# Normalisation scale in two halves, and a bias moved from the GELU to VectorE, in a two-layer decoder

### Which function is being tuned?

```python
x = x + _L0_attn_ref(_layernorm(x), ...)    # 16 narrow heads, causal; GELU of the heads, then a 512 x 128 product
x = x + _L0_xattn_ref(_layernorm(x), ...)   # cross-attention with a mask
x = x + _L0_ffn_ref(_layernorm(x), ...)     # 128 -> 512 -> GELU -> 128
x = x + _L1_attn_ref(_layernorm(x), ...)    # rotary attention, 16 heads of 64
x = x + _L1_xattn_ref(_layernorm(x), ...)   # cross-attention
x = x + _L1_ffn_ref(_layernorm(x), ...)     # router, 8 experts, top 2

def _layernorm(x, axis=-1, eps=1e-05):
    m = jnp.mean(x, axis=axis, keepdims=True)
    v = jnp.var(x, axis=axis, keepdims=True)
    return (x - m) / jnp.sqrt(v + eps)

# in _L0_attn_ref, V = _split_heads(x @ Wv + bv, H), and behind the softmax
o = jnp.einsum('bhqk,bhkd->bhqd', attn, V)
return x + jax.nn.gelu(o, approximate=False) @ Wf + bf
```

### What was edited?

The scale of the normalisation is made in two parts. The first 16 sequences' (rstd and shift) are made at the end of the stage before, and in setup all 32; the last 16's variance and root are made at the start of a stage and the rest in its third step or so, with a wait ahead of pair 8. In self-attention a VectorE addition puts L0_attn_bv onto v_o_all, and the projection has one GELU per pair of sequences, without a bias. VectorE's loop in the projection is unrolled.

```diff
-def ln_scale_dve(dve, v, ln):
...
+def ln_var(dve, v, var_ready, b0, b1):
+    dve.tensor_scalar(v["vareps"][:, b0:b1], v["moments"][:, b0:b1, 1], EPS, None, ALU.add).then_inc(var_ready, 1)
+def ln_root(act, v, var_ready, count, root_ready, b0, b1):
+    act.wait_ge(var_ready, count)
+    act.activation(v["root"][:, b0:b1], v["vareps"][:, b0:b1], ACT.Sqrt).then_inc(root_ready, 1)
+def ln_scale(dve, v, root_ready, count, chain, b0, b1):
...        (reciprocal, four operations and shift as before, on b0:b1)
@@ setup, vector
+            ln_var(dve, v, var_ready, 0, B)
...
+            ln_scale(dve, v, root_ready, 1, ln_chain, 0, B)
@@ narrow_attention, scalar
-            ln_scale_act(act, v, ln)
+            if cross:
+                ln_root(act, v, var_ready, 1, root_ready, HALF, B)
...
+                    if u == 1 and cross and t == NP + 4:
+                        ln_root(act, v, var_ready, 2, root_ready, 0, HALF)
@@ narrow_attention, vector
-            ln_scale_dve(dve, v, ln)
+            if cross:
+                ln_var(dve, v, var_ready, HALF, B)
...
                 dve.tensor_tensor(v["o_all"][:, n, :, b * S:(b + 1) * S], spreadb[:].rearrange("p (j t) -> p j t", j=NJ),
                                   raw[:, b, :].rearrange("p (j t) -> p j t", j=NJ), ALU.mult).then_inc(norm_done, 1)
+                dve.wait_ge(norm_done, i + 1)
+                o = v["o_all"][:, n, :, b * S:(b + 1) * S]
+                dve.tensor_tensor(o, o, v["L0_attn_bv"][:].unsqueeze(2).to_broadcast([P, NJ, S]), ALU.add)
...
+                    if u == 7 and cross and t == 2:
+                        ln_scale(dve, v, root_ready, 1, ln_chain, HALF, B)
+                    if u == 0 and cross and t == NP + 4:
+                        dve.wait_ge(upd, 5 * HALF // 2)
+                        ln_var(dve, v, var_ready, 0, HALF)
+                    if u == 4 and cross and t == NP + 4:
+                        ln_scale(dve, v, root_ready, 2, ln_next, 0, HALF)
+                    if u == 1 and cross and t == HALF // 2:
+                        dve.wait_ge(ln_chain, LN_OPS)
@@ gelu_projection, scalar
-                    for j in range(NJ):
-                        act.activation(g[:, p, j:j + 1, :], v["o_all"][:, bass.ds(t, 1), j, :], ACT.Gelu,
-                                       bias=v["L0_attn_bv"][:, j:j + 1]).then_inc(g_ready, 1)
+                    act.activation(g[:, p:p + 1], v["o_all"][:, bass.ds(t, 1)], ACT.Gelu).then_inc(g_ready, 1)
             run_steps(act, step, 0)
+            ln_root(act, v, var_ready, 1, root_ready, 0, HALF)
@@ gelu_projection, vector
+                if t == NP - 4:
+                    dve.wait_ge(upd, UPDATES * HALF // 2)
+                    ln_var(dve, v, var_ready, 0, HALF)
...
-            run_steps(dve, step, 0)
+            run_steps(dve, step, 0, peel=NP)
+            ln_scale(dve, v, root_ready, 1, ln_next, 0, HALF)
```

More of the change, by code:

```diff
@@ L77, in run_steps @@
         step(t, t % 2, exists)
-    with eng.Fori(peel // 2, NP // 2) as i:
-        step(i * 2, 0, lambda n: True)
-        step(i * 2 + 1, 1, lambda n: True)
+    if peel < NP:
+        with eng.Fori(peel // 2, NP // 2) as i:
+            step(i * 2, 0, lambda n: True)
+            step(i * 2 + 1, 1, lambda n: True)
     for t in range(NP, NP + depth):
         step(t, t % 2, exists)
-def ln_scale_dve(dve, v, ln):
[L88 to L103, removed]
@@ L106, in ln_scale_act @@
-def ln_scale_act(act, v, ln):
-    act.wait_ge(ln["var_ready"], 1)
-    act.activation(v["root"][:], v["vareps"][:], ACT.Sqrt).then_inc(ln["root_ready"], 1)
+LN_OPS = 6
+HALF = B // 2
+def ln_var(dve, v, var_ready, b0, b1):
[3 more added lines that the diff above has]
+    act.activation(v["root"][:, b0:b1], v["vareps"][:, b0:b1], ACT.Sqrt).then_inc(root_ready, 1)
@@ new lines, in ln_scale @@
+def ln_scale(dve, v, root_ready, count, chain, b0, b1):
+    of = lambda name: v[name][:, b0:b1]
+    dve.wait_ge(root_ready, count)
+    dve.reciprocal(of("rstd0"), of("root")).then_inc(chain, 1)
+    dve.wait_ge(chain, 1)
+    dve.tensor_tensor(of("newton"), of("rstd0"), of("rstd0"), ALU.mult).then_inc(chain, 1)
+    dve.wait_ge(chain, 2)
+    dve.tensor_tensor(of("newton"), of("newton"), of("vareps"), ALU.mult).then_inc(chain, 1)
+    dve.wait_ge(chain, 3)
+    dve.tensor_scalar(of("newton"), of("newton"), -0.5, 1.5, ALU.mult, ALU.add).then_inc(chain, 1)
+    dve.wait_ge(chain, 4)
+    dve.tensor_tensor(of("rstd"), of("rstd0"), of("newton"), ALU.mult).then_inc(chain, 1)
+    dve.wait_ge(chain, 5)
+    dve.scalar_tensor_tensor(of("shift"), v["moments"][:, b0:b1, 0], -1.0, of("rstd"), ALU.mult, ALU.mult).then_inc(chain, 1)
@@ L151, in setup_phase @@
                                                             sem("masks_zero"), sem("masks_ready"))
+        var_ready, root_ready, ln_chain = sem("var_ready"), sem("root_ready"), sem("ln_chain")
         last_zero, row_loaded = sem("last_zero"), sem("row_loaded")
@@ L185, in _ @@
                 act.dma_start(dst, src).then_inc(small_loaded, 16)
+            ln_root(act, v, var_ready, 1, root_ready, 0, B)
         @block.gpsimd
@@ L224, in _ @@
                 dve.bn_aggr(v["moments"][:, b, :], stats[:, b, :]).then_inc(stat_ready, 1)
+            dve.wait_ge(stat_ready, 2 * B)
+            ln_var(dve, v, var_ready, 0, B)
             dve.wait_ge(row_loaded, 16)
@@ L302, in narrow_attention @@
             mask = sb("mask", [P, LANES, 2, 2, S], F32R)
-        ln = {k: sem(k) for k in ["var_ready", "root_ready", "chain"]}
+        var_ready, root_ready, ln_chain, ln_next = sem("var_ready"), sem("root_ready"), sem("ln_chain"), sem("ln_next")
         key_rows, query_rows = sem("key_rows"), sem("query_rows")
@@ L980, in gelu_projection @@
         g_ready, y_ready, upd = sem("g_ready"), sem("y_ready"), sem("upd")
+        var_ready, root_ready, ln_next = sem("var_ready"), sem("root_ready"), sem("ln_next")
         expb, exp_ready = c.enter_context(nc.psum_tensor("wf_exp", [P, 512], F32)), sem("exp_ready")
@@ L1003, in step @@
                     wait(pe, upd, UPDATES * (t - 2) + 1)
-                    pe.wait_ge(g_ready, NJ * (t + 1))
+                    pe.wait_ge(g_ready, t + 1)
                     for b in range(2):
@@ L1116, in _ @@
             run_steps(act, step, 1)
+            ln_root(act, v, var_ready, 2, root_ready, 0, HALF)
         @block.vector
         def _(dve):
-            ln_scale_dve(dve, v, ln)
+            ln_var(dve, v, var_ready, HALF, B)
             dve.memset(xn[:, :, :, D - 1:D], 1.0)
             def step(t, p, has):
+                if isinstance(t, int) and t == NP:
+                    dve.wait_ge(upd, UPDATES * HALF // 2)
+                    ln_var(dve, v, var_ready, 0, HALF)
+                if isinstance(t, int) and t == NP + 2:
+                    ln_scale(dve, v, root_ready, 2, ln_next, 0, HALF)
                 if has(t):
                     wait(dve, xT_ready, t - 1)
+                    if not isinstance(t, int):
+                        dve.wait_ge(ln_chain, LN_OPS)
                     for b in range(2):
@@ L1131, in step @@
                                           ALU.mult, ALU.add).then_inc(ln_done, 1)
+                if isinstance(t, int) and t == 2:
+                    ln_scale(dve, v, root_ready, 1, ln_chain, HALF, B)
                 n = t - 1
@@ L1353, in _ @@
                 for u in range(8):
+                    if u == 4 and t == 2:
+                        ln_scale(dve, v, root_ready, 1, ln_chain, HALF, B)
+                    if u == 4 and t == NP + 1:
+                        dve.wait_ge(upd, 3 * HALF)
+                        ln_var(dve, v, var_ready, 0, HALF)
+                    if u == 3 and t == NP + 3:
+                        ln_scale(dve, v, root_ready, 2, ln_next, 0, HALF)
+                    if u == 0 and t == HALF // 2:
+                        dve.wait_ge(ln_chain, LN_OPS)
                     if u == 3 and has(t - 4):
```

### What does the profiler show before the change?

One profiled execution on the slowest core, in us unless ns is written; L12 is line 12 of the kernel. 1 busy time (PEld: TensorE's weight loads), 2 busy tenths in 40 slices (PEclk: granted clock), 3 DMA queues, 4 the chain that ended last, 5 costly groups with the idle time before them and its releaser, 6 DMA issues. The chain is left out here.

```text
span 1617.0 us, 44099 instructions
## 1 busy us (share of the span) xinstructions
PE 1372.8 (85%) x15720; PEld 1097.5 (68%) x15720; DVE 1144.4 (71%) x4141; ACT 802.1 (50%) x1969; POOL 754.3 (47%) x1091
## 2 busy tenths in 40 slices
PE   1699999848999997879999999999754887868998
PEld 0477767726676666757887778777533666658898
DVE  5677776478898755568778877787445666657877
ACT  1455555624555554425555565565522666543332
POOL 3877775055444321147666766666336544230000
PEclk9999999958999998989999999999975999868999
DMA  4433331045555330000000000000004444200000
GB/s 125 116 94 92 100 91 37 1 137 174 180 159 159 105 102 1 18 22 2 2 2 2 2 2 2 2 2 2 1 20 133 132 132 127 61 1 8 14 16 16
DMA packets 80627, 96.75 MB, mean 60 GB/s; under 512 B 11374, under 2 KB 71086, under 8 KB 75058
## 3 DMA queue, kind: packets, MB, share of 16 engines
q1 hardware_dynamic: 74978, 92.10, 19.4%
q10 hardware_dynamic: 5456, 2.12, 0.5%
HBM read 71.68 MB, written 21.00 MB: 57 GB/s over the span
## 5 line engine op out<-in xcount | busy, mean ns | idle before, releaser
L1253 POOL TENSOR_TENSOR rot_qk<-rot_turns 128x512 f32<-128x512 f32 x128 | 164.0, 1281 | 160.7 <-DVE rot_turns L1374 157.6
L635 ACT ACTIVATE cross_expT<-cross_scoreB 128x512 f32<-128x512 f32 x256 | 150.2, 600 | 104.6 <-PE cross_scoreB L820 91.8
L1291 ACT COPY rot_pT<-rot_turn 128x512 f32<-128x512 f32 x128 | 82.1, 641 | 161.9 <-PE rot_out L1452 157.0
L751 DVE CUSTOM_DVE_ANT_0 self_seen<-self_scoreA,v_causal 128x128 bf16<-128x128 f32 x512 | 113.5, 282 | 68.8 <-PE self_scoreA L820 68.8
L1244 POOL TENSOR_TENSOR rot_probs<-rot_probs,rot_inv 128x512 f32<-128x512 f32 x128 | 133.1, 1042 | 24.4 <-DVE rot_inv L1337 22.2
L1271 ACT ACTIVATE rot_probs<-rot_score,rot_negmax 128x128 f32<-128x128 f32 x512 | 142.6, 437 | 0.0
L751 DVE CUSTOM_DVE_ANT_0 cross_seen<-cross_scoreA,cross_mask_q 128x128 bf16<-128x128 f32 x512 | 117.4, 286 | 33.3 <-PE cross_scoreA L820 33.2
L744 DVE TENSOR_REDUCE cross_negmax<-cross_scoreA 128x4 f32<-128x512 f32 x128 | 87.3, 688 | 71.2 <-PE cross_scoreA L820 69.1
L1374 DVE TENSOR_TENSOR rot_turns<-rot_proj,v_rope_cos 128x512 f32<-128x512 f32 x128 | 87.8, 686 | 55.4 <-PE rot_proj L1026 55.3
L820 PE MATMUL cross_scoreA<-cross_ks,cross_qs 125*128 125x128 bf16 x1024 | 106.3, 230 | 21.3 <-DMA cross_ks<-mask_scratch 8.4
L820 PE MATMUL cross_scoreB<-cross_qs,cross_ks 128*128 128x128 bf16 x1024 | 105.7, 228 | 17.1 <-DMA cross_qs<-cross_mT 16.1
(11 more groups left out here) (301 smaller groups left out, 3999.0 us busy)
## 6 DMA issues: line engine op xcount, KB each, us to landing
stack_scratch<-cross_part SPq DMA_DIRECT2D x32, 384.0 KB, 2.6
cross_qs<-stack_scratch SPq DMA_DIRECT2D x64, 192.0 KB
cross_ks<-stack_scratch SPq DMA_DIRECT2D x64, 192.0 KB
stack_scratch<-self_part SPq DMA_DIRECT2D x16, 384.0 KB
self_qs<-stack_scratch SPq DMA_DIRECT2D x32, 192.0 KB
self_ks<-stack_scratch SPq DMA_DIRECT2D x32, 192.0 KB
v_w_up<-in_L_ffn_up_weights SPq DMA_DIRECT2D x9, 512.0 KB, 6.5
v_w_down<-in_L_ffn_down_weights SPq DMA_DIRECT2D x9, 512.0 KB, 7.3
```

The source lines that it names most:

```text
L635: act.activation(expT[:, j % 4, :], scoreB[j % 2][:], ACT.Exp).then_inc(exp_done, 1)
L751: dve.tensor_tensor_reduce(seen[:, (8 * k + u) % 3, i, :], scoreA[u % 2][:, i * S:(i + 1) * S], hidden, -1.0, 3e38, ALU.add, ALU.min, to[: ...
L1253: pool.tensor_tensor(qk[:, n % 2, u % 2, u // 2], turns[:, i % 2, 0], turns[:, i % 2, 1, ::-1, :], ALU.add).then_inc(rotated, 1)
L1291: act.copy(pT[:, un % 2, :], turnb[:]).then_inc(pT_ready, 1)
```

### How fast was the old version?

| what | value |
|---|---|
| time, median of 3 | 1617.99 us |
| time of the profiled execution | 1618.91 us |
| its span | 1617.0 us |
| mean granted TensorE clock | 0.934 |
| TensorE busy | 1372.8 us (85%) |
| VectorE busy | 1144.4 us (71%) |
| ScalarE busy | 802.1 us (50%) |
| GpSimd busy | 754.3 us (47%) |
| self-attention, 80 to 240 us: TensorE / VectorE busy | 148.6 / 116.2 us of 160 |
| projection, 292 to 330 us: TensorE / ScalarE busy | 35.4 / 28.5 us of 38 |

### Did it help?

Run time went up by 1.1%.

| | before | after |
|---|---|---|
| median time | 1618.11 us (1616.47 to 1618.27, 4 runs) | 1636.80 us (1630.23 to 1640.53, 4 runs) |
| profiled execution, its span | 1618.91 us, 1617.0 us | 1630.23 us, 1628.5 us |
| mean granted TensorE clock of it | 0.934 | 0.941 |

The ratio is 1.0109, with a 95% interval of 1.0084 to 1.0133: the change makes the kernel slower by about 18 us. The profiled execution of after is the fastest of its four, so its stages add up to only 11.5 us.

What follows compares the result with a forecast made beforehand. The prediction took VectorE and TensorE, both at their edge in self-attention, and the stage starts to decide the time: 1618 + 20 - 13 - 1 = 1624 us, lowered to 1622 us for absorbed stalls, range 1608 to 1629.

Steps and rivals of the forecast that it cites:

- The side and its mechanism: Slower (chance 0.46): in self-attention VectorE and TensorE are both at their edge, so the bias addition lengthens each half step.
- The first mis-sized term: Self-attention's bias addition: about 0.7 us in each of 28 half steps, nearly all passed on; with the drain, +20 us.
- The second mis-sized term: Scale in halves: earlier first tile, -2.5 to -4.5 us in each of six stages, less behind GpSimd's clearing; net -13 us.
- The GELU's size: Projection: GELUs are hidden behind TensorE, so fewer calls shorten only its first fill, -1 us.
- 2 us off for stalls absorbed: Whole kernel: a part of the stalls may be absorbed, so 1622 us was said where the sum gave 1624.

### Why was the prediction wrong?

The main cause of the measured outcome is the bias addition's place in self-attention. That stage runs in steps, one for each pair of sequences, and each step has two halves, one addition in each. The addition stands between the product into v_o_all and the next maxima of the scores, where VectorE's work already set when TensorE could go on. With the bias addition and the single GELU alone the kernel was 2.3% slower than before (1649.89 against 1615.35 us); with the same additions moved to where VectorE waits for TensorE, and the scale in halves kept, it took 1615.53 us, no more than the kernel before, while the change as it was made is 1.1% slower than it.

**The side and its mechanism were right.** The prediction gave 1622 us, 4 us slower than before, and said that TensorE and VectorE are both at their edge in self-attention although TensorE looks like the busy one, and that the addition would stretch each half step. The step went from 14.67 to 16.95 us, and self-attention took 26.6 us more in the changed kernel. Two terms of its sum were mis-sized, both to the same side: the addition was put too low, and the gain of the scale in halves too high.

**The first mis-sized term is the addition.** The prediction put 28 half steps x 0.7 us = 19.6 us, from the product's 0.69 us. The measured step grew by 2.28 us where it had said 1.4 us. It is made up so, from the timeline of the changed kernel: the two additions of a step take 0.91 and 1.63 us and each waits 0.03 us for its product, together 2.60 us; the normalisation of two tiles takes 1.53 instead of 1.07 us, +0.46; together 3.06 us. VectorE's idle time shrinks from 2.00 and 1.98 to 1.81 and 1.38 us, which takes back 0.79. That leaves 2.27 us. So two errors stood against each other: I took the addition as costing its columns and nothing else as getting longer, which is too little by 1.2 and 0.46 us per step, and I took all of it as passed on, where 0.8 us was absorbed. The prediction had TensorE waiting for the maxima 0.15 us in each half step; the trace of the kernel before has this wait in one half of the step only.

**How the step's 2.28 us become the stage's 26.6 us.** From the starts of the products into v_o_all: ten steps, in which new pairs still enter, are 2.27 us longer each, 22.7 us; the four behind them, with less other work in them, are 4.8 us longer together. These 14 steps are the prediction's 19.6 us, and cost 27.5 us. The stage's end is 1.0 us longer. Two of the ten steps are 1.2 us longer still, 18.14 us, 2.4 us in all; in each of them the granted clock fell to 0.5, the lower of its two levels, for 3.4 us. The first product comes 4.3 us earlier, 3.0 of them by the earlier first tile; in that stretch (50 to 84 us) the kernel before also has 6.8 us at a granted clock of 0.5, the changed one none. Both times the clock fell right behind a wait of TensorE for the maxima; of the second, the windows view and the timeline of the changed kernel:

```profile
204.00:207.00 3.00, 3.00 (x41) 2.32 (x40) 2.25 (x17) 0.60 (x1) 2.83 (x6) 0.50 0.17 25
```

```profile
203.89 0.59 PE L848 MATMUL self_scoreA<-self_ks,self_qs 125*128 125x128 bf16 x4 [1.82 <-DVE self_negmax L770]
```

The kernel with the bias addition and the single GELU alone has three such stretches between the first product and the stage's drain; the other four kernels, whose steps are 14.67 to 15.77 us, have none there. So the longer wait seems to cost a little clock as well; no run tried this by itself.

**Why the addition is longer than its columns.** The product has one operand in PSUM and takes 0.69 us whatever GpSimd does; with the product run twice in the addition's place and the bias left out, none took over 0.694 us, the step was 15.77 us and the kernel took 1622.35 us. The addition has both operands in SBUF, and that is the other half of the step's growth. The timeline of the changed kernel, VectorE and GpSimd:

```profile
142.78 0.85 POOL L557 TENSOR_TENSOR v_x<-v_x,self_xn 128x256 f32<-128x256 f32 x1 [0.22 <-DVE self_xn L795]
143.27 0.91 DVE L734 TENSOR_TENSOR v_o_all<-v_o_all,v_L_attn_bv 128x512 f32<-128x512 f32 x1
...
150.40 1.15 POOL L568 TENSOR_TENSOR self_rest<-self_qk,self_part 128x512 f32<-128x512 f32 x1
150.48 1.63 DVE L734 TENSOR_TENSOR v_o_all<-v_o_all,v_L_attn_bv 128x512 f32<-128x512 f32 x1
```

Each time the addition starts while a GpSimd operation runs (to 143.63 and to 151.55), and ends about 0.55 us after that one's end (144.18, 152.11), as if it had waited and then run. In the stage's drain, with GpSimd done, it takes 0.69 us; and where it starts 0.04 us ahead of a GpSimd operation (261.65) it takes 0.69 us too, and GpSimd's operation 1.15 instead of 0.64 us:

```profile
261.65 0.69 DVE L734 TENSOR_TENSOR v_o_all<-v_o_all,v_L_attn_bv 128x512 f32<-128x512 f32 x1
...
313.33 0.69 DVE L734 TENSOR_TENSOR v_o_all<-v_o_all,v_L_attn_bv 128x512 f32<-128x512 f32 x1
```

The Trainium skill, "SBUF — State Buffer", section "Who interferes with whom", says that a VectorE tensor_tensor with both inputs in SBUF contends with GpSimd's reads, and that the second to start blocks until the first has finished. These rows agree: 1.63 us where GpSimd's operation started first, 0.69 us where the addition started first or GpSimd was idle. No run here took GpSimd's operation away, so that it is this operation that blocks rests on the rows and on the kernel with the product twice.

**The second mis-sized term is the gain of the scale in halves.** The prediction put -13 us, for the earlier first tile at the start of each of six stages. Alone it made the kernel 5.7 us faster (ratio 0.9965, 0.9937 to 0.9993). The first tile does come earlier by what was said, 5.2 us for TensorE's first transposition in the experts' stage, but that stage ends only 2.5 us earlier: the tiles made at once run beside GpSimd's work (six in 5.00 us, one of them 2.38 us beside a GpSimd operation of 2.35 us; four in 1.11 us before), and the second half's scale still has to be made in the first steps. In the first cross-attention GpSimd's clearing holds the first tile for 2.7 us, as it held the variance before; TensorE's first transposition there comes 2.3 us earlier. How the lost part divides among the stages stays open: between executions the longer stages move by as much.

**The GELU's size was met by luck.** The prediction said that the GELUs are hidden behind TensorE and that fewer calls shorten only the first fill of the projection, -1 us. With the bias and the single GELU alone the projection took 1.1 us less, but its first product came as late as before (3.07 against 3.05 us behind the stage's start). The time from TensorE's first product to its last fell, from 34.3 to 32.7 us: before, its weight loads had waited for GELUs in the middle of the stage (1.1 us between 300 and 320 us). A part of this may be the clock's, which rose from 0.5 to 1.0 at 9.1 us behind the stage's start before and at 7.8 us here. With all of the change this time is 30.8 us and the stage 2.4 us shorter; VectorE's unrolled loop has a part in that, which no run parts from the rest.

**The sum.** Said: +20 - 13 - 1, and then 2 us off for stalls absorbed, 1622 us. Measured, by the ratios: the parts alone +36.5 us (bias and GELU, 0.0226 x 1615) and -5.7 us (halves, 0.0035 x 1615), the change +17.6 us (0.0109 x 1618). These don't add up as they stand; most of the difference goes with the granted clock: with all times brought to one clock by the slope given under "What was not expected", they are +30.1, -7.4 and together +21.0 us, and 30.1 - 7.4 = 22.7 us. Against the sum's +6 us (20 - 13 - 1) the addition with the GELU is about 11 us more than said and the halves' gain about 6 us less.

### What carries over to other kernels?

An engine with 27% idle time, as VectorE here, can still set the pace: look at where its idle time lies, and put new work ahead of an operation that already waits, not between two that the other engine waits for. Cost an added operation by its operands' memories as well as by its columns: an operation with two operands in SBUF took up to 2.4 times its own length beside GpSimd here (1.63 against 0.69 us), one with an operand in PSUM never took longer. An earlier first tile was worth less than the time by which it was earlier (2.5 of 5.2 us in the experts' stage), where the work that was taken from its way moves into the next steps of the same pipeline.

### What was not expected?

The time of one and the same kernel goes with the mean TensorE clock that its run was granted. The kernel with the halves alone took 1598.75 us at a granted clock of 0.945 and 1618.29 us at 0.928; over its ten runs the correlation is -0.99. Fitted over all runs of this study, each kernel around its own mean, 0.01 of granted clock is 9.9 us. The runs of the halves alone had 0.9349 in the mean, those of the kernel before on the same chip 0.9372, those of the changed kernel 0.938. Brought to 0.936 with that slope, the means are 1617.1 us (before), 1609.7 (halves alone), 1647.2 (bias and GELU alone), 1622.7 (product twice), 1613.7 (addition moved) and 1638.1 us (the change). Why one run or kernel is granted less than another was not tried. In self-attention, where the loss arises, the granted clock was 1.00 from 120 to 200 us in the changed kernel as in the kernel before, so the step's 2.28 us owe nothing to it. Single stages move with it too: the second cross-attention took 232.7 us at a granted clock of 0.851 (before), 226.8 at 0.874 (the change) and 226.9 at 0.882 (bias and GELU alone, with the scale as before), so its 5.9 us are no gain of the halves that these traces show.
